# A two-part image kernel: order of the opening work, the ScalarE reordering copy, and bn_stats over pairs

**Trace summary.** One profiled execution on the slowest core, in us unless ns is written; L12 is line 12 of the kernel. 1 busy time (PEld: TensorE's weight loads), 2 busy tenths in 40 slices (PEclk: granted clock), 3 DMA queues, 4 the chain that ended last, 5 costly groups with the idle time before them and its releaser, 6 DMA issues.

```text
span 294.8 us, 5208 instructions
## 1 busy us (share of the span) xinstructions
PE 243.9 (83%) x2256; PEld 218.5 (74%) x2256; DVE 257.1 (87%) x221; ACT 130.0 (44%) x202; POOL 15.9 (5%) x35
## 2 busy tenths in 40 slices
PE   0127999979996999719999999999999967898793
PEld 0126799868894559709989999998989856866682
DVE  0899989999957968999999999999999998997820
ACT  2374677956915500650446232341611425235743
POOL 2000000003300100120100101010101000000000
PEclk9999999996555999987999999999999999899999
DMA  7910000008990240397330071548610030000123
GB/s 228 364 44 0 0 6 3 2 0 158 199 209 10 54 90 0 80 204 144 71 73 2 0 144 36 109 94 192 124 22 0 0 108 37 2 0 0 47 96 145
DMA packets 6758, 22.84 MB, mean 77 GB/s; under 512 B 2768, under 2 KB 3024, under 8 KB 4944
## 3 DMA queue, kind: packets, MB, share of 16 engines
q0 software_dynamic: 2160, 13.63, 23.2%
q1 hardware_dynamic: 4288, 8.16, 8.5%
q10 hardware_dynamic: 288, 0.72, 0.8%
HBM read 6.79 MB, written 2.10 MB: 30 GB/s over the span
## 4 chain that ended last, share of the span: by engine, by line
DVE 60%; PE 25%; issue 8%; DMA 2%; ACT 2%; SPq 0%; DVEq 0%; ACTq 0%
DVE ring L898 31%; PE psum L1115 7%; PE psum L1146 6%; DVE coef L637 5%; PE psum L1232 4%; DVE first_two L981 4%; PE psum L1156 3%; DVE stats L911 3%; DMA ring<-in_x 2%; DVE coef L941 2%; PE psum L1093 2%; PE psum L1063 2%; ACT coef L369 2%; DVE coef L906 2%; DVE lo_s L722 2%
## 5 line engine op out<-in xcount | busy, mean ns | idle before, releaser
L898 DVE TENSOR_TENSOR ring<-coef,state 128x2048 f32<-128x2048 f32 x51 | 113.5, 2288 | 5.0 <-PE psum L1156 4.7
L1156 PE MATMUL psum<-mats,ring 128*128 128x128 f32 x816 | 98.1, 280 | 13.3 <-DVE ring L898 13.2
L1156 PEld LDWEIGHTS psum<-mats,ring 128*128 128x128 f32 x816 | 92.9, 145 | 17.0 <-DVE ring L898 16.6
L369 ACT ACTIVATE state<-psum 128x1024 f32<-128x1024 f32 x36 | 35.1, 1028 | 87.0 <-PE psum L1156 72.7
L637 DVE SCALAR_TENSOR_TENSOR coef<-coef 128x2048 f32<-128x2048 f32 x16 | 36.6, 2290 | 6.4 <-PE psum L1115 5.5
L1115 PEld LDWEIGHTS psum<-coef,state 32*128 32x128 f32 x672 | 27.2, 253 | 1.6 <-issue 1.6
L1115 PE MATMUL psum<-coef,state 32*128 32x64 f32 x672 | 27.8, 340 | 0.0
L369 ACT ACTIVATE coef<-psum 128x512 f32<-128x512 f32 (+1 forms) x22 | 17.2, 789 | 13.1 <-PE psum L1115 9.2
L1232 PE MATMUL psum<-hi,dense_m 128*128 128x512 f32 x48 | 19.4, 404 | 0.5 <-DVE lo L947 0.5
L1232 PE MATMUL psum<-lo,dense_m 128*128 128x512 f32 x48 | 18.9, 393 | 0.0
L369 ACT ACTIVATE coef<-coef 128x2048 f32<-128x2048 f32 (+1 forms) x10 | 17.6, 1781 | 2.4 <-DVE coef L820 2.3
(11 more groups left out here) (130 smaller groups left out, 278.1 us busy)
## 6 DMA issues: line engine op xcount, KB each, us to landing
first_two<-coef POOLq DMA_DIRECT2D x7, 1024.0 KB, 7.3
coef<-coef POOLq DMA_DIRECT2D x4, 1024.0 KB, 9.0
coef<-in_x SPq DMA_DIRECT2D x2, 1024.0 KB, 5.9
coef<-in_wide_taps SPq DMA_DIRECT2D x3, 384.0 KB, 7.9
ring<-in_x SPq DMA_DIRECT2D x2, 512.0 KB, 6.7
ring<-in_x SPq DMA_DIRECT2D x1, 1024.0 KB, 10.2
out<-coef SPq DMA_DIRECT2D x2, 512.0 KB, 3.1
out<-coef SPq DMA_DIRECT2D x4, 256.0 KB, 2.9
```

The lines of the kernel that those rows point to most:

```text
L369: return nc.scalar.activation(dst, src, func, **kw)
L898: V.tensor_tensor(wc(ring[:, slot, :]), wc(coef[:, t, a, :]), h_at(t, k, dw, dc), ALU.mult)\
L1156: ins = mm(slot_ap(name)[:, (j % 8) * 128:(j % 8) * 128 + 128], src[:, j * 128:j * 128 + 128], ident, is_transpose=True, start=first and j ...
```

**Starting point.**

| | before |
|---|---|
| time, median of 3 runs | 296.47 us |
| the profiled execution | 296.63 us, span 294.8 us |
| VectorE (DVE) busy | 257.1 us, 87% |
| TensorE (PE) busy | 243.9 us, 83% |
| ScalarE (ACT) busy | 130.0 us, 44% |
| chain that ended last | DVE 60%, PE 25%, issue 8%, DMA 2%, ACT 2% |

**Reference program.**

```python
def reference(x, ...):                       # x: (8, 32, 32, 64) float32, NHWC
    x = x + L0_conv_ref(gn(x), ...)
    x = x + L1_conv_ref(gn(x), W, b)         # ternary 3x3 convolution, relu
    return x

def gn(v, G=32, eps=1e-05):                  # groups of 2 channels over the whole image
    g = v.reshape(B_, H_, W_, G, C_ // G)
    m = jnp.mean(g, axis=(1, 2, 4), keepdims=True)
    s = jnp.var(g, axis=(1, 2, 4), keepdims=True)
    return ((g - m) / jnp.sqrt(s + eps)).reshape(v.shape)

def L0_conv_ref(s0, ...):
    g = relu(bn(dwconv(h, wg)));  g1 = relu(bn(dwconv(h, wg1)))   # 3x3 depthwise
    gy, gx = sobel(h)
    Dx = 1.0 / (gy * gy / 4 + 1.0);  Dy = 1.0 / (gx * gx / 4 + 1.0)
    ux = 0.5 * (roll(g, 1, axis=2) - roll(g, -1, axis=2))
    vy = 0.5 * (roll(g1, 1, axis=3) - roll(g1, -1, axis=3))
    Ax, Ay, Bx, By, E = g * DT, g1 * DT, Dx * DT, Dy * DT, (ux + vy) * DT
    D = 1.0 / (1.0 + 2.0 * Bx + 2.0 * By)
    ...
    for _ in range(5):
        prev = h
        h = D * (c0 * h0 - 2.0 * E * h + cm_x * roll(h, 1, axis=2) + cp_x * roll(h, -1, axis=2)
                 + cm_y * roll(h, 1, axis=3) + cp_y * roll(h, -1, axis=3))
        h = h + D * (2.0 * DT) * s0
        h0 = prev
    return relu(bn(h))
```

**Modification.**

- The PSUM slots of the opening are handed out in another order, and the first tile's two turning jobs (`t2_0_*`) come behind its Sobel jobs, on TensorE and on ScalarE.
- The copy that brings the state into the convolution's order leaves VectorE (where it also scaled) and becomes a ScalarE copy of the scaled state, `reorder`.
- On VectorE the norm constants are computed in front of the sums of x; the matrices are loaded through SyncE's queue behind x; each inverse root has one operation less.
- On ScalarE the square of `gx_1_0` (`sobel_square(1, 1, 0)`) comes in front of `d_of(0)`.
- In the second norm `bn_stats` runs over pairs of images (the interleaved even and odd statistics are two images), and `bn_aggr` is gone: TensorE adds the two halves.

```diff
@@ -49,10 +49,10 @@
 
 
 
-    early = [("mean_0", 0), ("var_0", 1), ("mean_1", 2), ("wsum", 0), ("t2_0_0", 3), ("t2_0_1", 0), ("gy_0_0", 1),
-             ("gy_0_1", 2), ("gx_0_0", 3), ("var_1", 1), ("gx_0_1", 0), ("cv_0_0", 2), ("cv_0_1", 3), ("cv_0_2", 0),
-             ("cv_0_3", 1), ("t2_1_0", 2), ("t2_1_1", 3), ("gy_1_0", 0), ("gy_1_1", 1), ("gx_1_0", 2), ("gx_1_1", 3),
-             ("alpha", 0), ("cv_1_0", 1), ("cv_1_1", 2), ("cv_1_2", 3), ("cv_1_3", 0), ("dv_1_0", 2), ("dv_1_1", 3)]
+    early = [("mean_0", 0), ("var_0", 1), ("mean_1", 2), ("wsum", 0), ("gy_0_0", 1), ("gy_0_1", 2), ("gx_0_0", 3),
+             ("var_1", 1), ("gx_0_1", 0), ("t2_0_0", 1), ("t2_0_1", 2), ("cv_0_0", 3), ("cv_0_1", 0), ("cv_0_2", 1),
+             ("cv_0_3", 2), ("t2_1_0", 3), ("t2_1_1", 0), ("gy_1_0", 1), ("gy_1_1", 2), ("gx_1_0", 3), ("gx_1_1", 0),
+             ("alpha", 1), ("cv_1_0", 2), ("cv_1_1", 3), ("cv_1_2", 0), ("cv_1_3", 1), ("dv_1_0", 2), ("dv_1_1", 3)]
     jobs = list(early)
 
     def halves(name, t):
@@ -124,10 +124,10 @@
         rs_y = sb("rs_y", [128, NORMS])
         rs_t = sb("rs_t", [128, NORMS])
         wred = sb("wred", [128, 8])
-        stats = sb("stats", [128, BT, 2, 6])
-        mv = sb("mv", [128, TILES, BT, 2])
+        stats = sb("stats", [128, TILES, 2, BT, 3])
         minus1 = sb("minus1", [128, 1])
-        gn2 = sb("gn2", [128, TILES, 6, BT])
+        gn2 = sb("gn2", [128, TILES, 5, BT])
+        spreads = sb("spreads", [128, TILES, 2, BT])
         psum = ctx.enter_context(nc.psum_tensor("psum", [128, SLOTS, HALF], f32))
 
 
@@ -267,6 +267,7 @@
         def _(sp):
             for h in range(2):
                 sp.dma_start(half(x_in[0], h), x_nat[0][:, :, h * HALF:(h + 1) * HALF]).then_inc((x_loaded[0], x_loaded0b)[h], 16)
+            sp.dma_start(mats[:, :, :].rearrange("p m n -> p (m n)"), matrices).then_inc(mats_in, 16)
             for q in range(2):
                 sp.dma_start(taps_at[q][:, 0:4 * 6 * W], wide_taps[q]).then_inc(taps_in[q], 16)
             sp.dma_start(x_in[1], x_nat[1]).then_inc(x_loaded[1], 16)
@@ -392,6 +393,12 @@
                 copy(s[:, 1:1 + W, 0:1], s[:, 1:1 + W, C:C + 1]).then_inc(done, 1)
                 copy(s[:, 1:1 + W, C + 1:C + 2], s[:, 1:1 + W, 1:2]).then_inc(done, 1)
 
+            def reorder(t):
+
+                act.wait_ge(s_ready, t + 1)
+                copy(s_grouped[t].rearrange("p (g a w e) -> p a w g e", e=2, a=CP, w=W),
+                     h_at(t, 0).rearrange("p w (a g e) -> p a w g e", a=CP, e=2)).then_inc(s_grouped_ready, 1)
+
             def to_depthwise(t, h):
 
                 name = f"t2_{t}_{h}"
@@ -454,7 +461,6 @@
 
 
             act.dma_start(bn[:, :, :].rearrange("p k n -> p (k n)"), norms).then_inc(bn_in, 16)
-            act.dma_start(mats[:, :, :].rearrange("p m n -> p (m n)"), matrices).then_inc(mats_in, 16)
             nc.scalar.preload_act_table_set("natural_log_exp_and_others")
             rsqrt_first(128, NORMS)
             act.wait_ge(ones_ready, 1)
@@ -468,10 +474,7 @@
             act.wait_ge(wl_in, 32)
             copy(wabs, wl, ACT.Abs, accum_out=wred[:, 0:1]).then_inc(wabs_ready, 1)
             scale_taps(range(5, 8))
-            to_depthwise(0, 0)
-            to_depthwise(0, 1)
-            act.wait_ge(s_ready, 1)
-            wrap(0, 0, s_halo)
+            reorder(0)
             scale_taps(range(8, 10))
             square_of(1)
             sobel_square(0, 0, 0)
@@ -479,8 +482,12 @@
             sobel_square(0, 1, 0)
             rsqrt_first(128, GROUPS)
             sobel_square(0, 1, 1)
+            to_depthwise(0, 0)
+            to_depthwise(0, 1)
+            wrap(0, 0, s_halo)
             scale_taps(range(10, 16))
             reciprocal_first(0)
+            reorder(1)
             to_natural(0, 0)
             to_natural(0, 1)
             to_natural(0, 2)
@@ -494,8 +501,8 @@
             copy(minus_g, gN[0], scale=-1.0).then_inc(minus_ready, 1)
             sobel_square(1, 0, 0)
             sobel_square(1, 0, 1)
+            sobel_square(1, 1, 0)
             d_of(0)
-            sobel_square(1, 1, 0)
             sobel_square(1, 1, 1)
             wait_reader(act, "gx_1_0")
             wait_reader(act, "gx_1_1")
@@ -652,12 +659,11 @@
                 dve.wait_ge(rs_given, asked[0])
                 y, v, a = rs_y[0:p, 0:n], rs_in[0:p, 0:n], rs_t[0:p, 0:n]
                 then(V.tensor_tensor(a, y, y, ALU.mult))
-                then(V.tensor_tensor(a, a, v, ALU.mult))
-                then(V.tensor_scalar(a, a, -0.5, 1.5, ALU.mult, ALU.add))
+                then(stt(a, a, -0.5, v, ALU.mult, ALU.mult))
                 if wide:
                     y, a = (v.unsqueeze(2).broadcast_to([p, n, 2]) for v in (y, a))
                     dst = dst.rearrange("p (n e) -> p n e", e=2)
-                then(V.tensor_tensor(dst, y, a, ALU.mult))
+                then(stt(dst, a, 1.5, y, ALU.add, ALU.mult))
 
             def over_w(ap32):
 
@@ -700,17 +706,9 @@
                                           ALU.mult, ALU.add))
                 leave(f"var_{t}")
 
-            def scale_grouped(t):
-
-                dve.wait_ge(xm_ready, 2 * t + 2)
-                rs = root(t).rearrange("p (a g e) -> p a g e", a=CP, e=2).unsqueeze(2)
-                V.tensor_tensor(s_grouped[t].rearrange("p (g a w e) -> p a w g e", e=2, a=CP, w=W),
-                                h_at(t, 0).rearrange("p w (a g e) -> p a w g e", a=CP, e=2),
-                                rs.broadcast_to([128, CP, W, CG // 2, 2]), ALU.mult).then_inc(s_grouped_ready, 1)
-
             def scale_s(t):
                 s = h_at(t, 0)
-                dve.wait_ge(s_grouped_ready, t + 1)
+                dve.wait_ge(xm_ready, 2 * t + 2)
                 signal(V.tensor_tensor(s, s, root(t).unsqueeze(1).broadcast_to([128, W, C]), ALU.mult), s_ready, t + 1)
 
             def split_hi(t):
@@ -725,14 +723,10 @@
             dve.wait_ge(bn_in, 16)
             gamma, beta, mean, var = (bn[:, i, :] for i in range(4))
             ask_rsqrt(V.tensor_scalar(rs_in[:, :], var, BN_EPS, None, ALU.add))
-            sum_x(0, 0)
-            sum_x(0, 1)
             rsqrt(128, NORMS, var)
             then(V.tensor_tensor(gamma, gamma, var, ALU.mult))
             V.tensor_scalar(scales[:, :, :].rearrange("p v g -> p (v g)"), gamma[:, 0:2 * CG], DT, None, ALU.mult)\
                 .then_inc(scales_ready, 1)
-            mean_of(0)
-            centre(0)
             then(V.tensor_tensor(mean, mean, gamma, ALU.mult))
             then(V.tensor_tensor(beta, beta, mean, ALU.subtract))
             then(V.tensor_scalar(shift[:, :], beta[:, 2 * CG:], DT, None, ALU.mult))
@@ -741,12 +735,15 @@
             signal(V.tensor_copy(shift_hi[32:33, :], shift[32:33, :]), shift_hi_ready, 1)
             V.tensor_tensor(shift_rows[32:33, :], shift[32:33, :], shift_hi[32:33, :].bitcast(f32), ALU.subtract)\
                 .then_inc(shift_ready, 1)
+            sum_x(0, 0)
+            sum_x(0, 1)
+            mean_of(0)
+            centre(0)
             sum_squares(0)
             sum_x(1, 0)
             ask_scale(0)
             sum_x(1, 1)
             rsqrt(128, GROUPS, root(0), wide=True)
-            scale_grouped(0)
             mean_of(1)
 
             def threshold():
@@ -907,27 +904,27 @@
                                           half(coef[:, t, 0, :], h), ALU.add), f"tx_{t}_{h}")
                     wait_reader(dve, f"tx_{t}_{h}")
                     x1 = half(coef[:, t, 2, :], h).rearrange("p (j h b) -> p j h b", b=BT, h=H)
-                    for b in range(BT):
-                        ins = V.bn_stats(stats[:, b, h, :], x1[:, :, :, b])
-                then(ins)
-                for b in range(BT):
-                    ins = V.bn_aggr(mv[:, t, b, :], stats[:, b, :, :].rearrange("p a s -> p (a s)"))
-                signal(ins, mv_ready, t + 1)
+                    for b in range(0, BT, 2):
+                        V.bn_stats(stats[:, t, h, b:b + 2, :].rearrange("p b s -> p (b s)"), x1[:, :, :, b:b + 2])\
+                            .then_inc(mv_ready, 1)
 
             def spread(t):
 
-                wait_job(dve, f"mean2_{t}")
-                frees(V.tensor_copy(gn2[:, t, 0, :], slot_ap(f"mean2_{t}")[:, 0:BT]), f"mean2_{t}")
-                wait_reader(dve, f"mean2_{t}")
-                then(V.tensor_tensor(gn2[:, t, 1, :], mv[:, t, :, 0], gn2[:, t, 0, :], ALU.subtract))
-                then(V.tensor_tensor(gn2[:, t, 1, :], gn2[:, t, 1, :], gn2[:, t, 1, :], ALU.mult))
-                signal(V.tensor_tensor(gn2[:, t, 2, :], mv[:, t, :, 1], gn2[:, t, 1, :], ALU.add), q_ready, t + 1)
+                name = f"mean2_{t}"
+                wait_job(dve, name)
+                both = slot_ap(name)[:, 0:BT].unsqueeze(1).broadcast_to([128, 2, BT])
+                d = spreads[:, t, :, :]
+                then(stt(d, both, -0.5, stats[:, t, :, :, 1], ALU.mult, ALU.add))
+                then(V.tensor_tensor(d, d, d, ALU.mult))
```

(16 more changed lines are left out.)

**Predicted.** VectorE was taken to bound the kernel first, then TensorE. 9.4 us gained by the divergence's end and 1.4 us at the kernel's end sum to 10.8 us off 296.47: 286 us, range 282 to 292.5.

**After the run.** Run time went down by 2.7%.

The changed kernel takes 289.13 us, the median of 4 runs (287.77 to 290.27), beside 297.0 us for the kernel before (4 runs): a ratio of 0.9734, 95% interval 0.9676 to 0.9791. It is faster by 2.7%. The medians differ by 7.9 us; the spans of the two profiled executions, 294.8 and 287.7 us, differ by 7.1 us, and the rest of the text accounts for these 7.1.

A forecast was written before the change was run, and what follows sets the result against it.

The forecast's parts named there:

- The gap closes and the clock holds behind it: TensorE before tile 1's convolution: the 2.2 us gap at 64.5 to 66.9 closes; 384 matmuls cost 11.8 instead of 20.0 us.
- ScalarE squares one more Sobel result: On ScalarE, the fourth Sobel square ahead of D frees the second convolution's slot, closing TensorE's 2.2 us gap.
- The convolution ends near 79 us, and the divergence starts at 83 and ends at 100.6: TensorE, second tile: convolution ends near 79 instead of 90.4 us; divergence waits for ScalarE's evacuations, takes 17.32 us, ends at 100.6.
- 9.4 us were forecast at this point: At the end of the second tile's divergence: 100.6 instead of 110.05 us, 9.4 us gained, which VectorE keeps.
- a second tile at low clock: Tile 1's convolution on TensorE: if only this tile's clock stays low, the kernel takes 292 us.
- The opening gains 3 to 4.5 us near 60 us and little arrives: VectorE's opening: two 2.29 us reorderings leave, norm constants fill a wait; 3 to 4.5 us gained at 60 us, little arrives.
- the prediction had 0.5 us sooner: Second Sobel on TensorE, in the opening: it ends only some 0.5 us sooner.
- The risk that TensorE idles before the first Sobel: TensorE's opening: clock falls, stays at half through tile 0's convolution, costing 8 us and giving 301; slower overall had chance 0.04.
- The end gives 1.4 us: Kernel's end: bn_aggr (0.44 us a tile), its waits and one operation per inverse root go, 1.4 us in both tiles.
- bn_stats over pairs is cheaper per element, not equal: Second norm on VectorE: bn_stats over pairs was taken to cost as much per element as before.

**Why the prediction was right, and where it missed.**

The main cause of the gain, 7.1 us in span and 7.9 us in the median: TensorE no longer stands idle for 2.2 us in front of the second tile's depthwise convolution, so the granted clock stays at 1.00 up to 81.3 us, where before it fell to 0.50 at 68.5 us. The convolution takes 18.9 us instead of 23.5 and starts 1.4 us earlier, the divergence behind it starts 6.4 us earlier, and 5.35 us of that are left where VectorE resumes its products. In two kernels that differ only in nine matmuls put into that idle time, with the convolution's start the same (both with the accumulating transfers beside it cut to 64 columns), it took 24.9 and 13.2 us, and the spans were 295.5 and 286.9 us.

- The gap closes and the clock holds behind it: right. The Trainium skill, "TensorE: Matmul & The Clock Gate", Part 1, names two states of the clock, half and full rate; the traces agree, with 0.50 and 1.00 and values between them only where a window spans a change.
- ScalarE squares one more Sobel result (the third of the second tile, which the prediction calls the fourth) ahead of D, and this closes the gap: only half right. Put alone into the kernel before, this swap gave 289.01 us, as much as the whole change. Taken out of the changed kernel it cost nothing (289.64 us): there the sum for D is ready 3.75 us sooner, and D starts before the square's input is there. The gain has two sufficient causes in the change, and the prediction named one.
- The convolution ends near 79 us, and the divergence starts at 83 and ends at 100.6: this step failed. They were 84.39, 86.36 and 104.70 us, and the divergence took 18.34 us where the prediction had kept the 17.32 us of before. TensorE stood still for 0.45 and 2.96 us inside the convolution with nothing to wait for, and the clock fell at about 81.3 us, so the last products and the first 5 us of the divergence ran at half clock. With the accumulating transfers of that stretch cut short the stands vanished, the convolution took 13.2 us, and it ended at 77.92, the divergence at 100.50 us, as forecast. At half clock such a stand had never shown, so no row of the kernel before told of it. It is why 9.4 us were forecast at this point and 5.35 measured. That 289 us still lay in the range of 282 to 292.5 us is partly luck: the upper end had room for a second tile at low clock, and part of this came, by a stand that was not foreseen.
- The opening gains 3 to 4.5 us near 60 us and little arrives: right. It was 3.75 us in VectorE's work, and VectorE then waited 3.93 us for D, starting its next product 0.28 us later than before. Beyond closing the gap, the opening work gave nothing that shows, and on TensorE it cost: the second Sobel ended at 65.45 us, 1.0 us later than before, where the prediction had 0.5 us sooner. The first tile's convolution needs its turned state, which is now made right ahead of it; ScalarE had taken back the first half at 39.83 us, and the convolution started at 40.25 us instead of 39.25. The kernel with only the swap, without this, reached the first sums 2.4 us before the changed kernel.
- The risk that TensorE idles before the first Sobel, that the clock falls there, and that it stays at half through the first tile's convolution came true in part, and not by that mechanism. The first 14 Sobel matmuls took 5.9 us instead of 3.5. But the idle stretch of 4.0 us ahead of them did not slow the engine: the small matmuls in front of it already took 0.63 us a pair, in both kernels, and 0.30 us later. What had changed is that in the kernel before the 16 turning matmuls came first and were the slow ones (3.62 us, where 16 of them later took 2.2). Full speed was there by 30.2 us, and tile 0's convolution took the usual time.
- The end gives 1.4 us: 1.1 measured, by another way. (Of the 1.7 us between the spans behind the first sums, 0.6 are a last store that took longer in the one profiled execution of the kernel before.) bn_stats over pairs is cheaper per element, not equal: 1.29 us for two instead of 2.15 us for four on the same 1,024 elements. With bn_aggr gone, tile 0's VectorE work up to the next product fell from 7.3 to 4.9 us. But VectorE then waited 1.93 us for TensorE's group mean, behind sums that TensorE does in its fixed order, and 0.5 us was left. For tile 1 the mean stood behind the first dense block and VectorE waited 2.07 us; 0.8 us was left of that part, and 0.2 us were lost between the two. Some 0.8 us of this wait is again the clock: it was 0.50 from 252 to 255 us, and the first four matmuls of that block took 1.8 us instead of 1.0.

The tail of the changed kernel, where the work saved became a wait (timeline of VectorE), and one half of the statistics in the kernel before:

```profile
228.31 1.29 DVE L908 BATCH_NORM_STATS2 stats<-coef 128x6 f32<-128x512 f32 x2
...
233.73 0.17 DVE L644 SCALAR_TENSOR_TENSOR spreads<-psum,stats 128x8 f32<-128x8 f32 x1 [1.93 <-PE psum L1209]
...
257.27 1.29 DVE L908 BATCH_NORM_STATS2 stats<-coef 128x6 f32<-128x512 f32 x2
...
260.63 0.17 DVE L644 SCALAR_TENSOR_TENSOR spreads<-psum,stats 128x8 f32<-128x8 f32 x1 [2.07 <-PE psum L1209]
```

```profile
260.57 2.15 DVE L911 BATCH_NORM_STATS2 stats<-coef 128x6 f32<-128x256 f32 x4
```

What stays open: why the stand is 2.96 us in the changed kernel and 0.29 us with the swap alone, under the same transfers. The convolution runs 1.2 us earlier there, and the instruction packets came at 66.9 and 73.7 us instead of 70.2 and 77.9, but no run moved this alone. The kernels with the transfers cut ran once each. And no run tried the second norm or a single part of the opening alone.

**What to carry to other kernels.**

Look at the granted clock in each stage before pricing it: a gap of 2.2 us on TensorE cost 8.6 us of span behind it, and one line of order on another engine removed it. A few useless matmuls kept the clock too, but gained only 1.8 us while the transfers ran, as a second stand came. When an engine gets faster, ask what else it draws on: 1.7 times as many matmuls a microsecond (98 in 3 us against 96 in 5) had, it seems, to be fetched through DMA engines that transfers kept full. Parts of a change that reach the same wait do not add up, so undo and do each alone before crediting it.

**What the runs showed of the hardware.**

- TensorE can stand still for up to 2.96 us with no semaphore to wait for, in a stretch of short matmuls (64 columns, 29 ns each at full clock) while accumulating transfers fill the DMA engines; with these cut it did not. In six such stands it went on 1.3 to 1.5 us after a 16 KB instruction packet had ended. At half clock, with 52 ns each, the same code ran through the same transfers without a break.
- At half clock, in the kernel before, the convolution kept TensorE busy from 66.9 to 90.4 us, and the clock did not rise; it rose 3.1 us into the divergence, with its matmuls of 512 columns. In the stretches at full clock the same convolution did not make it fall.
- The length of the idle time does not tell when it falls. With the swap alone it fell near 79.4 us, 0.8 us into an idle stretch; with the gap of 2.2 us in the kernel before, 1.6 us after the idle stretch had ended.
- The granted clock reads 1.00 from the start of the span, but the first Sobel matmuls of the changed kernel took twice as long until about 30 us:

```profile
19.23 0.63 PE L1243 MATMUL psum<-gsum,mats 128*128 128x32 f32 x2 [1.54 <-DVE gsum L678]
...
24.67 3.06 PE L1089 MATMUL psum<-hi_s,sobel_m 128*128 128x512 f32 x7 [4.00 <-DVE hi_s L717]
...
27.52 2.82 PE L1089 MATMUL psum<-lo_s,sobel_m 128*128 128x512 f32 x7
...
30.18 1.64 PE L1089 MATMUL psum<-hi_s,sobel_m 128*128 128x512 f32 x7
...
35.19 0.30 PE L1248 MATMUL psum<-gsum,mats 128*128 128x32 f32 x2
```

437 ns each on average in the row at 24.67 us, then 234 at 30.18 us: before the first recorded change of the clock the durations tell, not the column.
